# A pipelined retention and expert kernel: scores in eight tiles, moved ahead of the step's other products, with six further moves of order and banks

## The diff under test

Eight things move. Each score matmul, of 32 rows by 128 columns of weights, becomes two of 32 by 64, one for each head of a pair, in their own half of the columns. The scores move from behind `t1` to the front of the step, behind `var`, so that `v` follows `t1`. The product with the state (`earlier`) follows `values` at once, ahead of `w1a`. The transposes `tq` and `tk` move ahead of `w1b` and `rt`. On ScalarE the copies of q and k move ahead of the second GELU; on VectorE two of the four causal products move ahead of the `wo` addition and two behind the normalisation's statistics, ahead of the `w2` addition. `wo` goes to bank 4, `p0` to bank 3, which it shares with `y`, and `kv1` to bank 4. Two waits for the first step's gating are added.

```diff
         BANK_USES = [
-            ("var", 1, -1, vare_ready), ("wo", 7, -2, attn_added), ("w2", 1, -3, ffn_added), ("t1", 0, 1, xT_ready),
-            ("s0", 2, 0, probs_ready[0]), ("s1", 5, 0, probs_ready[1]), ("s2", 6, 0, probs_ready[2]),
-            ("s3", 7, 0, probs_ready[3]), ("v", 0, 1, v_ready), ("p0", 1, 1, qkv_read[0]), ("p1", 2, 1, qkv_read[1]),
+            ("var", 1, -1, vare_ready), ("s0", 2, 0, probs_ready[0]), ("s1", 5, 0, probs_ready[1]),
+            ("s2", 6, 0, probs_ready[2]), ("s3", 7, 0, probs_ready[3]), ("wo", 4, -2, attn_added), ("w2", 1, -3, ffn_added),
+            ("t1", 0, 1, xT_ready), ("v", 0, 1, v_ready), ("p0", 3, 1, qkv_read[0]), ("p1", 2, 1, qkv_read[1]),
             ("g", 5, 1, gate_ready), ("p2", 6, 1, qkv_read[2]), ("p3", 7, 1, qkv_read[3]), ("t2", 0, -2, x2T_ready),
-            ("w1a", 1, -2, ha_ready), ("w1b", 5, -2, hb_ready), ("rt", 7, -1, z1_ready), ("tq", 2, 1, q_ready),
-            ("tk", 0, 1, kT_ready), ("kv0", 6, 1, kv_read), ("kv1", 5, 1, kv_read),
+            ("y", 3, 0, y_ready), ("w1a", 1, -2, ha_ready), ("tq", 2, 1, q_ready), ("tk", 0, 1, kT_ready),
+            ("w1b", 5, -2, hb_ready), ("rt", 7, -1, z1_ready), ("kv0", 6, 1, kv_read), ("kv1", 4, 1, kv_read),
         ]
...
             def project(t, j):
                 free(f"p{j}", t)
+                if t == 0 and j == 0:
+                    pe.wait_ge(g_slots, 1)
...
             def scores():
                 for i in range(SUBS):
-                    for r in range(4):
-                        rows = cols(r, 32)
-                        last = pe.matmul(place(f"s{r}")[:, cols(i, HP)], kT[rows, i].rearrange("p m n -> p (m n)"),
-                                         qT[rows, cols(i, HP)], start=True, stop=True, tile_position=(32 * r, 0))
+                    for m in range(2):
+                        for r in range(4):
+                            rows = cols(r, 32)
+                            last = pe.matmul(place(f"s{r}")[cols(m, HP), cols(i, HP)], kT[rows, i, m], qT[rows, cols(i, HP)],
+                                             start=True, stop=True, tile_position=(32 * r, HP * m))
...
                     last.then_inc(var_psum, 1)
+                if sa:
+                    pe.wait_ge(kT_ready, n(0))
+                    pe.wait_ge(q_ready, n(0))
+                    for r in range(4):
+                        free(f"s{r}", t)
+                    scores()
                 if sf:
                     free("wo", t)
...
                     transposes("t1", lambda j: xhat[:, j, :], t1_psum)
                 if t == -1:
                     gating(2, 3)
-                if sa:
-                    pe.wait_ge(kT_ready, n(0))
-                    pe.wait_ge(q_ready, n(0))
-                    for r in range(4):
-                        free(f"s{r}", t)
-                    scores()
                 if sp_:
...
                 if sa:
-                    need(pe, y_ready, n(-1))
+                    free("y", t)
                     pe.wait_ge(vpair_ready, n(0))
                     pe.wait_ge(probs_ready[3], n(0))
                     values(par).then_inc(av_done, 1)
+                    pe.wait_ge(scanned, n(0))
+                    earlier().then_inc(inter_done, 1)
                 if sf:
                     free("w1a", t)
                     pe.wait_ge(x2T_ready, n(-2))
                     mm(place("w1a")[:, :], w1_all[:, layer_of(t - 2), 0:P], x2T[:, :]).then_inc(w1a_psum, 1)
-                if sa:
-                    pe.wait_ge(scanned, n(0))
-                    earlier().then_inc(inter_done, 1)
-                if sf:
-                    free("w1b", t)
-                    mm(place("w1b")[:, :], w1_all[:, layer_of(t - 2), P:2 * P], x2T[:, :]).then_inc(w1b_psum, 1)
-                if sg and t < STEPS:
-                    spread(t, n)
                 if sp_:
...
                     transposes("tk", lambda j: qk[:, j, P:2 * P], tk_psum)
+                if sf:
+                    free("w1b", t)
+                    mm(place("w1b")[:, :], w1_all[:, layer_of(t - 2), P:2 * P], x2T[:, :]).then_inc(w1b_psum, 1)
+                if sg and t < STEPS:
+                    spread(t, n)
+                if sp_:
                     free("kv0", t)
...
...
-                    act.wait_ge(w1b_psum, n(-2))
-                    act.activation(hT[:, 1, :], place("w1b")[:, :], ACT.Gelu_apprx_tanh).then_inc(hb_ready, 1)
                 if sp_:
                     act.wait_ge(tq_psum, n(1))
...
                     last.then_inc(kT_ready, 1)
+                if sf:
+                    act.wait_ge(w1b_psum, n(-2))
+                    act.activation(hT[:, 1, :], place("w1b")[:, :], ACT.Gelu_apprx_tanh).then_inc(hb_ready, 1)
...
+                if sa:
+                    causal_scores(t, n, 0)
+                    causal_scores(t, n, 1)
                 if sf:
                     dve.wait_ge(wo_psum, n(-2))
...
                     ln_stats(t - 2, ln2, n(-2))
+                if sa:
+                    causal_scores(t, n, 2)
+                    causal_scores(t, n, 3)
                 if sh:
...
-                if sa:
-                    for r in range(4):
-                        causal_scores(t, n, r)
                 if sp_:
                     rotate(t, par, n, 0)
```

More of the change, by code:

```diff
@@ L413, in gate_rows @@
                 pe.wait_ge(ln0_odd if g % 2 else ln0_even, g // 2 + 1)
+                if g == GC:
+                    pe.wait_ge(qkv_read[0], 1)
                 if g == GC + 1:
@@ L481, in experts @@
             def experts():
-                for b in (0, 1, 2, 5, 6, 7):
+                for b in (0, 1, 2, 4, 5, 6, 7):
                     pe.wait_ge(*last_use(b, 0, EXPERTS_AT))
@@ L507, in scores @@
                 for i in range(SUBS):
-                    for r in range(4):
-                        rows = cols(r, 32)
-                        last = pe.matmul(place(f"s{r}")[:, cols(i, HP)], kT[rows, i].rearrange("p m n -> p (m n)"),
-                                         qT[rows, cols(i, HP)], start=True, stop=True, tile_position=(32 * r, 0))
-                        if i == SUBS - 1:
-                            last.then_inc(scores_psum[r], 1)
+                    for m in range(2):
[3 more added lines that the diff above has]
+                                             start=True, stop=True, tile_position=(32 * r, HP * m))
+                            if i == SUBS - 1 and m == 1:
+                                last.then_inc(scores_psum[r], 1)
             def values(par):
```

## What the kernel has to compute

```python
for i in range(L):                      # L = 4, H = 8 heads of DH = 16
    Yr = _retention(_layer_norm(X), Wq[i], Wk[i], Wv[i], Wg[i], Wo[i], ...) + X
    X = gelu(_layer_norm(Yr) @ W1[i]) @ W2[i] + Yr

# retention
Q, K = _rotate(Q, cos, sin), _rotate(K, cos, -sin)
att = jnp.einsum('bnhd,bmhd->bhnm', Q, K) * Dm      # Dm: decay, causal
Y = jnp.einsum('bhnm,bmhd->bnhd', att, V)
Y = (Y - mu) * rsqrt(var + EPS) * gn_s + gn_b        # per head
return swish(x @ Wg) * Y @ Wo
```

## Where the time went without the edit

| | before |
|---|---|
| median of 3 runs | 709.78 us |
| the profiled execution, its own time | 712.06 us |
| its span in the profile | 710.3 us |
| TensorE busy (PE) | 649.0 us, 91% |
| VectorE busy (DVE) | 480.3 us, 68% |
| GpSimd busy (POOL) | 432.4 us, 61% |
| ScalarE busy (ACT) | 417.4 us, 59% |
| mean granted TensorE clock | 0.962 |
| TensorE's share of the chain that ended last | 45% |

### Its profile

The page is one execution under the profiler, slowest core; times in us unless marked ns, Lnnn a source line. Parts: engine busy times, 40 slices in busy tenths (PEclk is TensorE's granted clock), DMA queues, the critical chain, the costliest instruction groups (busy, mean ns, idle before and its releaser), DMA issues.

```text
span 710.3 us, 28934 instructions
## 1 busy us (share of the span) xinstructions
PE 649.0 (91%) x12188; PEld 520.2 (73%) x12188; DVE 480.3 (68%) x1562; ACT 417.4 (59%) x861; POOL 432.4 (61%) x424
## 2 busy tenths in 40 slices
PE   2788899869999989999999999999999999999864
PEld 1666678747877877887878887888887887878642
DVE  6685888811211368888777888877788888887531
ACT  4544677733342277677667777666667777677322
POOL 5267767701011388888777777777777777777440
PEclk9978999979999999999999999999999999999976
DMA  9930000023341100000000000000000000000001
GB/s 298 370 95 22 18 18 18 18 70 95 117 140 54 38 11 11 11 11 11 6 8 6 7 9 10 6 7 7 6 6 7 7 7 23 20 22 25 21 20 30
DMA packets 26833, 29.96 MB, mean 42 GB/s; under 512 B 3016, under 2 KB 21456, under 8 KB 26448
## 3 DMA queue, kind: packets, MB, share of 16 engines
q1 hardware_dynamic: 23344, 21.28, 9.6%
q0 software_dynamic: 3072, 6.82, 3.3%
q10 hardware_dynamic: 288, 0.01, 0.0%
HBM read 18.65 MB, written 9.45 MB: 40 GB/s over the span
## 4 chain that ended last, share of the span: by engine, by line
PE 45%; DVE 8%; issue 6%; POOL 5%; ACT 1%; DMA 0%; POOLq 0%; DVEq 0%; ACTq 0%
PE bank L405 27%; PE bank L510 6%; PE bank L400 5%; PE bank L529 4%; PE bank L519 3%; POOL rstd L1066 3%; DVE ysb L1040 2%; DVE zT L1044 2%; DVE halfsums L810 1%; POOL rs L1066 1%; DVE halfsums L977 1%; DVE vare L994 1%; ACT xhat L695 1%; POOL qk L1136 0%; POOL rows_now L1110 0%
## 5 line engine op out<-in xcount | busy, mean ns | idle before, releaser
L1066 POOL TENSOR_TENSOR rstd<-vare,power 128x16 f32<-128x16 f32 x64 | 186.7, 2919 | 40.3 <-DVE vare L994 37.4
L810 DVE TENSOR_TENSOR probs<-bank,cst 128x512 f32<-128x512 f32 x128 | 79.5, 684 | 50.1 <-PE bank L510 50.1
L695 ACT ACTIVATE xhat<-res,nmr,rs 128x128 f32<-128x128 f32 x256 | 105.1, 485 | 14.0 <-POOL nmr L1083 14.0
L1066 POOL TENSOR_TENSOR rs<-ve,power 128x4 f32<-128x4 f32 (+1 forms) x68 | 72.6, 1067 | 63.2 <-DVE ve L850 54.6
L405 PE MATMUL bank<-wqkv_all,xT 128*128 128x256 f32 (+1 forms) x512 | 102.7, 346 | 0.0
L405 PEld LDWEIGHTS bank<-wqkv_all,xT 128*128 128x128 f32 x512 | 78.5, 200 | 21.4 <-issue 15.5
L1136 POOL TENSOR_TENSOR qk<-rc,rs_ 128x256 f32<-128x256 f32 x104 | 73.8, 729 | 29.0 <-DVE rs_ L810 28.9
L405 PE MATMUL bank<-x2T,w_all 128*128 128x512 f32 x128 | 76.0, 680 | 1.9 <-ACT x2T L761 1.9
L405 PE MATMUL bank<-w_all,hT 128*128 128x128 f32 x512 | 67.0, 285 | 4.9 <-DVE vare L994 0.9
L405 PEld LDWEIGHTS bank<-w_all,hT 128*128 128x128 f32 x512 | 61.4, 196 | 11.6 <-DVE vare L994 9.3
L510 PE MATMUL bank<-qT,kT 32*128 32x64 f32 x2048 | 67.3, 281 | 0.0
(11 more groups left out here) (105 smaller groups left out, 1274.1 us busy)
## 6 DMA issues: line engine op xcount, KB each, us to landing
e_room<-in_ew SPq DMA_DIRECT2D x16, 256.0 KB, 3.3
slot_x<-e_hT SPq DMA_DIRECT2D x8, 320.5 KB, 13.5
e_room<-slot_x SPq DMA_DIRECT2D x8, 320.0 KB
slot_y<-e_room POOLq DMA_DIRECT2D x8, 320.0 KB, 4.3
xin<-in_x SPq DMA_DIRECT2D x4, 512.0 KB, 6.3
out<-xin SPq DMA_DIRECT2D x8, 256.0 KB, 2.3
ropec<-in_rope_c SPq DMA_DIRECT2D x2, 512.0 KB, 8.7
ropes<-in_rope_s SPq DMA_DIRECT2D x2, 512.0 KB, 10.0
```

The costliest lines, as they stand in the source:

```text
L695: last = act.activation(row(dst, j), row(x, j), ACT.Identity, bias=nmr[:, j:j + 1], scale=rs[:, j:j + 1])
L810: return nc.vector.tensor_tensor(out, a, b, op)
L1066: return nc.gpsimd.tensor_tensor(out, v, power[:, 0:v.shape[1]], ALU.pow)
```

## On the chip

Slower: a run takes 13.9% more time than it did.

The changed kernel took 809.67 us (median of 4 runs, 804.12 to 813.1) against 709.99 us for the kernel before (4 runs), a ratio of 1.1386 (95% interval 1.1307 to 1.1465). The forecast was 729 us, range 717 to 741.

The account below looks back on a forecast made before the run. TensorE was taken to bound the steps. Gap 0.93 less 0.2 (`w2` wait) less 0.1 (scores) gave 0.63 us per step, over 31 steps 19.5 us, so about 729 us, range 717 to 741.

Parts of the forecast that it names:

- That TensorE bounds the steps: In one step's period TensorE is busy 16.51 of 16.65 us, so time moves with its idle gaps and product lengths.
- A gap of 0.93 us between `t1` and `v`: With the scores gone from between them, `v` must wait for the copy of xT: about 0.93 us lost per step.
- That `w2` no longer waits until VectorE has read the variance: With the scores between variance and `w2`, the wait of `w2` for vare goes: about 0.2 us saved per step.
- The other moves reorder work that TensorE does anyway: Remaining moves in the step only reorder TensorE's work; no term of their own in the sum.
- A sum at full clock: Per-step sum 0.93 - 0.2 - 0.1 = 0.63 us, from rows at full granted clock, with no term for a lower clock.
- The scores hardly shorter, 0.1 us: Score records double from 64 to 128, at 14 ns about 1.8 us against 2.01; 0.1 us counted as saved per step.
- The strongest way to the other side: Eight score tiles overlap fully, scores drop to about 1.0 us, each step 0.3 us shorter: 701 us; faster overall given 0.10.
- That late sums of q and k would cost little: Later `wo` statistics delay GpSimd's sums, but the new gap leaves room; late sums would add some tenths per step.

## Looking back

### Why the prediction was wrong

The forecast was 729 us (717 to 741) and the kernel took 809.7. The main cause of the loss is the scores' new place at the front of the step: with the scores and the VectorE products that read them put back behind `t1`, and all else kept, the kernel took 722.3 us instead of 809.7. Over 20 equal steps the changed kernel is 3.14 us per step longer than that one (20.23 against 17.09): 0.96 us of waiting for xT, 0.69 us more of holes without a releaser, 0.19 us more of waiting until VectorE has read `kv0` or `kv1`, and 1.3 us more busy time, most of it from a lower granted clock. Of these the prediction had the first alone.

**That TensorE bounds the steps: right.** It was busy 329.8 of 332.9 us in 20 steps before, so idle stretches lengthen the step.

**A gap of 0.93 us between `t1` and `v`, as nothing covers the eviction of xT: right.** The wait was 19.2 us in 20 steps, 0.96 us each. It is the only new wait that the forecast counted.

**That `w2` no longer waits until VectorE has read the variance: right, priced a little high.** The forecast counted 0.2 us, though its own rows have `wo` ending at 443.41 and `w2` starting at 443.55, 0.14 us. The idle time ahead of `w2` was 2.6 us in 20 steps, 0.13 us each, and is 0.0 in the changed kernel.

**"The other moves reorder work that TensorE does anyway": the step that failed.** A move also changes who last used a bank. At the front of the step one score tile writes the bank that held `kv0`, and TensorE waits for VectorE to read it: 24.8 us in 20 steps, 1.24 us each, more than the gap foreseen. VectorE gets there late because the transposes `rt`, which its work ahead of that reading needs, were moved behind three other products: the reading ended 0.95 us after the variance in one step, against 0.30 us in the kernel before. With the scores back in their old place the wait stayed and moved to `wo`, 21.1 us in 20 steps, so it belongs to the late `rt` and the shared banks, and the place decides which product meets it. `rt` was not moved back by itself, so its share is worked out from the rows and not measured. The prediction looked at what is computed in each place, not at the `free` waits of the new table. With `kv0` in bank 3 this wait was zero.

**A sum at full clock: wrong.** The terms took the clock of the steps before, 1.00, for granted. With two idle waits a step, and holes in some, the granted clock over 20 steps was 0.93: in one step it was 1.00 up to the wait for `kv0`'s bank and 0.55 over the 3.8 us behind it, in the next it stayed at 1.00. What it costs is seen in matmuls whose work did not change. The rows of `w2` (w_all,hT) and `wo` in 20 steps (busy us, mean ns), first of the changed kernel:

```profile
L405 PE MATMUL bank<-w_all,hT 128*128 128x128 f32 x320 | 47.6, 313 | 0.0
L405 PE MATMUL bank<-wo_all,zT 128*128 128x128 f32 x160 | 32.7, 365 | 4.9 <-issue 4.9
```

of the kernel with the scores put back, at full clock:

```profile
L405 PE MATMUL bank<-w_all,hT 128*128 128x128 f32 x320 | 39.0, 275 | 0.0
L405 PE MATMUL bank<-wo_all,zT 128*128 128x128 f32 x160 | 23.2, 288 | 21.1 <-DVE halfsums L816 21.1
```

and of the changed kernel with matmuls that nobody reads in the wait ahead of the scores, again at full clock:

```profile
L405 PE MATMUL bank<-w_all,hT 128*128 128x128 f32 x320 | 39.3, 275 | 2.1 <-issue 2.1
L405 PE MATMUL bank<-wo_all,zT 128*128 128x128 f32 x160 | 23.4, 288 | 0.8 <-issue 0.8
```

Against the kernel with the scores put back, those two lose 8.6 and 9.5 us. The scores are busy 38.0 us against 31.9 put back and 35.3 with the filled wait, so 2.7 to 6.1 us of theirs are the clock's. Together that is 20 to 24 us in 20 steps, 1.0 to 1.2 us each. (The mean of 0.93 over 404.55 us stands for about 57 us at the lower level, 2 x 0.07 x 404.55.) That idleness is what lowers the clock was shown by those fillers: the clock was 1.00 in all 20 steps, though the scores started no sooner and the wait for xT (17.4 us) and 14.9 us of holes stayed. Not every wait does it: with the scores put back, `wo`'s wait of 1.05 us in every step left the clock at 1.00. The Trainium skill, "TensorE: Matmul & The Clock Gate", section "HAM oscillation — how this bites in real kernels", tells of a TensorE that waits for DMA between bursts and starts each next burst at half clock. The traces agree that the clock falls behind idle waits; the waits here are for other engines and, at 1.2 and 1.0 us, shorter than the DMA waits of some 3 to 5 us in its example, and there the measurement decides.

**The scores hardly shorter, 0.1 us: the right direction, the wrong size.** They fell from 2.01 to 1.58 or 1.60 us, by 0.4 us. The split alone, in the old order, gave 700.3 us, 1.5% less than before. The forecast priced the 128 records at the 14 ns of the smallest matmuls, 1.8 us, and then counted 0.1 us of the 0.2 that this gives; they took 12.5 ns. The old ones, at 31 ns, had weight loads of 128 columns. The Trainium skill, "TensorE: Matmul & The Clock Gate", section "LDWEIGHTS (loading the stationary operand)", states that a load's time goes by its columns and not by its rows; the trace agrees in direction, though not in proportion: with the split alone, at full clock, the scores' mean load fell from 186 to 130 ns over 20 steps with half the columns, its rows being 32 both times.

**Holes without a releaser: not in the forecast at all.** They were 0.98 us per step in the changed kernel (19.5 us in 20 steps) against 0.5 us in all 20 before. They grew with the density of small instructions: halving the score records cut them to 4.6 us, and taking the wait ahead of the scores away raised them to 29.1 us. So the doubled records and the scores' place work on each other: in the changed kernel, moving `kv0` to bank 3 alone saved 18 us and going back to 64 score records alone 2 us (within the spread), but both together 53 us.

**The strongest way to the other side, scores at 1.0 us and a time of 701 us: it did not happen.** The shortest scores were 1.58 us.

**That late sums of q and k would cost little: right**, no such wait shows in the 20 steps.

The ledger closes: 3.03 us more idle time per step (1.24 + 0.96 + 0.98, less what was there before) and 0.55 us more busy time (1.0 to 1.2 us of low clock, less 0.4 for the shorter scores; the small rest was not taken apart) make 3.58 us, from 16.65 to 20.23. The whole kernel lost 100 us, somewhat less than 31 such steps would (111 us); why the steps at the start and around the experts lost less was not looked into.

Outside the scores' place the change costs 22 us too: 722.3 us with the scores put back and all else kept, against 700.3 with eight tiles alone (the two were timed in different groups, sure to some 3 us). There `wo` waited 21.1 us in 20 steps for VectorE to read `kv1` in the bank that they now share, and the state product behind `values` met holes of 5.7 us, while TensorE's busy time fell by 7.6 us (314.7 against 322.3).

### What to carry to other kernels

Where one engine is busy 99% of a step, check each moved product for two things before its work: who used its bank last and when that engine gets round to reading it, and what covered the eviction that the next product needs. Price an idle gap of TensorE not by its length alone: here 2.2 us of idle waits and 1.0 us of holes per step brought 1.0 to 1.2 us more through the lower clock, while one wait of 1.05 us per step brought nothing more. And when a split doubles the number of small instructions, keep them apart from other dense runs: the same split gained 10 us in the old order; with the scores at the front, behind other short products, 64 records instead of 128 saved 36 us once `kv0` was in bank 3 (756.2 against 792.1, one run each).

### What the runs showed of the hardware

The holes without a releaser, in all eight kernels, stand at the same place in TensorE's instruction stream: counting weight loads, matmuls and its sequencer's semaphore instructions in order of time, the first weight load or matmul behind a hole is number 193 modulo 256 (counted from 0). That held for 1 such hole of over 0.25 us before, 22 after, 34 with `kv0`'s bank moved, 20 with the fillers, 12, 9, 9 and 4 in the others, 111 in all. The two that do not fit, 0.7 us each, stand early in the kernel before and in the one with the split alone, ahead of a `wo` that starts 0.1 us after VectorE has written its `zT`. In the changed kernel the last transfer of the instruction queue ahead of each of its 22 holes began 2.3 to 2.9 us before TensorE went on; that queue moved 113 packets in the 811 us. That points to instructions that arrive in blocks of 256 and that a dense run outpaces; it fits what was measured, also in kernels whose streams differ by 128 records a step or by the fillers, but no run moved a hole on purpose, so the mechanism itself is inferred.

Idle waits of 1.2 and 1.0 us in a step of 20 us, with holes in some steps, were enough to bring the lower clock in, several times in 20 steps; with all but 4.6 us of the holes gone the mean was still 0.92. With the first of the waits filled, the second and holes of up to 2.2 us in single steps did not, nor did one wait of 1.05 us in every step.
